# Cross-attention with a top-2 expert layer: loop entry reordered, third expert tile split by columns, expert sums stored when needed

**Profile.** One profiled execution on the slowest core, in us unless ns is written; L12 is line 12 of the kernel. 1 busy time (PEld: TensorE's weight loads), 2 busy tenths in 40 slices (PEclk: granted clock), 3 DMA queues, 4 the chain that ended last, 5 costly groups with the idle time before them and its releaser, 6 DMA issues.

```text
span 314.7 us, 5242 instructions
## 1 busy us (share of the span) xinstructions
PE 237.5 (75%) x1793; PEld 155.8 (50%) x1793; DVE 186.5 (59%) x648; ACT 67.5 (21%) x143; POOL 96.4 (31%) x152
## 2 busy tenths in 40 slices
PE   0877898989989999899897997421120768999970
PEld 0644544657566566575663654220010655786840
DVE  5545263696595766965747639368899670045152
ACT  2201503313324143133240150000000004532200
POOL 3750201055142430621604204410000058026563
PEclk9999997999999999999999589555555555999996
DMA  7240200031050050310300403220008714101330
GB/s 228 64 140 20 53 0 2 2 109 49 0 190 0 21 170 0 103 67 2 133 2 0 135 0 109 75 86 0 1 2 290 278 44 113 47 35 67 85 110 26
DMA packets 20120, 22.48 MB, mean 71 GB/s; under 512 B 3934, under 2 KB 18524, under 8 KB 20092
## 3 DMA queue, kind: packets, MB, share of 16 engines
q1 hardware_dynamic: 17564, 17.15, 17.0%
q0 software_dynamic: 1296, 3.80, 3.9%
q10 hardware_dynamic: 1232, 1.18, 1.2%
HBM read 11.25 MB, written 10.88 MB: 70 GB/s over the span
## 4 chain that ended last, share of the span: by engine, by line
PE 56%; DVE 24%; issue 7%; POOL 6%; DMA 3%; ACT 2%; SPq 1%; DVEq 0%; POOLq 0%; ACTq 0%
PE bank_a L1134 18%; PE t_ps L1134 14%; PE n_ps L1134 12%; PE bank_b L1134 10%; DVE junk L1003 4%; DVE neg_max L753 3%; DVE k_quads L742 2%; DVE recip_rows L772 2%; POOL state_table L505 2%; DMA bias_rows<-in_L_xattn_wv_bias 1%; DVE z L804 1%; POOL out L513 1%; PE bank_a L1137 1%; POOL rs_y L522 1%; DMA state_rows<-state_table,target_row 1%
## 5 line engine op out<-in xcount | busy, mean ns | idle before, releaser
L591 ACT ACTIVATE probs<-t_ps 77x512 f32<-77x512 f32 x64 | 32.7, 590 | 49.6 <-PE t_ps L1134 49.6
L416 POOL TENSOR_TENSOR rs<-mv,eps 128x2 f32<-128x2 f32 x16 | 3.7, 231 | 125.1 <-DVE mv L794 78.0
L772 DVE RECIPROCAL recip_rows<-bank_b 128x256 f32<-128x256 f32 x15 | 26.4, 1757 | 24.5 <-PE bank_b L1134 21.6
L753 DVE TENSOR_REDUCE neg_max<-n_ps 128x8 f32<-128x616 f32 x32 | 25.3, 791 | 17.8 <-PE n_ps L1134 17.8
L1134 PE MATMUL n_ps<-k_quads,q_t 64*128 64x308 f32 x128 | 25.9, 481 | 0.0
L490 POOL DMA_INDIRECT xe<-z_table,source_row x6 | 6.3, 1058 | 50.7 <-DVE target_row L1079 49.5
L1134 PE MATMUL t_ps<-xe_t,w_sb 128*128 128x320 f32 x64 | 20.7, 489 | 1.0 <-ACT b_t L656 1.0
L1134 PE MATMUL n_ps<-w_sb,probs 128*128 128x256 f32 (+1 forms) x96 | 21.4, 381 | 0.0
L1134 PE MATMUL n_ps<-counts,same_expert 128*128 128x3 bf16 x16 | 3.0, 187 | 22.5 <-DVE junk L1003 22.5
L1134 PE MATMUL t_ps<-q_t,k_quads 32*77 32x256 f32 x256 | 19.5, 422 | 0.0
L1134 PE MATMUL t_ps<-addend_t,add_rows_of 125*77 125x256 bf16 x128 | 17.9, 286 | 1.2 <-ACT addend_t L624 1.0
(11 more groups left out here) (249 smaller groups left out, 444.8 us busy)
## 6 DMA issues: line engine op xcount, KB each, us to landing
w_sb<-in_L_ffn_W SPq DMA_DIRECT2D x4, 1024.0 KB, 9.2
x_in<-in_x SPq DMA_DIRECT2D x8, 256.0 KB, 2.7
z_table<-z SPq DMA_DIRECT2D x8, 256.0 KB, 2.2
state_table<-z SPq DMA_DIRECT2D x8, 256.0 KB, 2.5
state_table<-x_beta SPq DMA_DIRECT2D x8, 256.0 KB, 2.8
out<-base SPq DMA_DIRECT2D x8, 256.0 KB, 3.0
state_table<-state_rows SPq DMA_DIRECT2D x1, 640.0 KB, 3.3
mask_in<-in_mask_BxSxS_ik SPq DMA_DIRECT2D x8, 77.0 KB, 3.0
```

Of the source, the lines that this page charges most:

```text
L416: nc.gpsimd.tensor_tensor(rs[:], mv[:, :, 1], eps[:], ALU.add).then_inc(added, 1)
L591: nc.scalar.activation(probs[0:SK, g, j].rearrange("k s q -> k (s q)"), t_ps[0:SK, j], ACT.Exp).then_inc(e_exp, 1)
L753: V.tensor_reduce(neg_max[:, t, g], n_ps[:, :, 0:J * SK].rearrange("p i (m k) -> p i m k", k=SK), AX.X, ALU.max, negate=True).then_inc(s_m ...
L772: V.reciprocal(recip_rows[:], bank[:, S:2 * S]).then_inc(s_recip, 1)
```

**Starting point.**

| what | before |
|---|---|
| time, median of 3 runs | 315.23 us |
| profiled execution, own time | 316.41 us |
| its span, instructions | 314.7 us, 5242 |
| TensorE matmul busy | 237.5 us (75%) |
| VectorE busy | 186.5 us (59%) |
| ScalarE busy | 67.5 us (21%) |
| GpSimd busy | 96.4 us (31%) |
| maxima of one part of the row scores | 791 ns, 32 of them |
| one part of the row scores (4 in the entry) | starts at 19.41, 21.46, 23.53 and 26.44 us |
| weight loads of one third y tile (64 rows) | 3.21 us |
| TensorE busy from 32 to 60 us | 25.18 of 28.00 us |

**Task.**

```python
# x (8, 256, 256), ctx (8, 77, 256), mask (8, 256, 77); 16 heads of 16; 8 experts, F = 1024
def reference(x, ctx, mask, ...):
    x = x + xattn(layernorm(x), ctx, ctx, mask)
    return x + ffn(layernorm(x))
def xattn(query, key, value, mask):
    q, k, v = heads(query @ wq + bq), heads(key @ wk + bk), heads(value @ wv + bv)
    scores = where(mask == 0, -1e9, q @ k.T / sqrt(16))
    return softmax(scores) @ v  @ wo + bo
def ffn(h):                       # N = 2048 tokens
    logits = h @ Wr + br
    top_vals, top_idx = top_k(logits, 2);  w = softmax(top_vals)
    # each expert takes its cap = 320 tokens of largest weight
    xe = h[tok];  h1 = gelu(xe @ W1[e] + b1[e]);  y = h1 @ W2[e] + b2[e]
    out = h;  out[tok] += y * gate
    return layer_norm(out) * gamma + beta
```

**Modification.** Entry of the pipeline (batches 0 and 1): the transposition of the bias rows moves from the start of TensorE's program to behind the first context, and goes to `n_ps`; normalised x of batch 0 is transposed between its keys and its values; batch 0's queries go to a bank of `t_ps` and no longer wait for keys and values; its row scores alternate between `n_ps` and two banks of `t_ps`; the value bias, its add on VectorE and the keys and values of batch 1 move behind the row scores. GpSimd's constants for the addends wait for the first normalised x. x has three buffers, and the third load is issued at the start. In the expert stage the 64-row tile of y is accumulated as two column groups, even f in PSUM partitions 0 to 63 and odd f in 64 to 127, and VectorE adds both. An expert's sums are scattered to the state table only if another expert follows; the first expert's output scatters come after the gather for the second.

```diff
-        x_in = sb("x_in", [P, 2, T, D])
+        x_in = sb("x_in", [P, 3, T, D])
...
+        def q_bank(b):
+            return t_ps[:, 0] if b == 0 else bank_a
+
+        def n_banks(b, k):
+            return t_ps[:, 2:4] if b == 0 and k % 2 == 1 else n_ps
...
             def load_x(b):
-                wait(sp, s_xbo, b - 1)
-                wait(sp, s_xn, b - 1)
+                wait(sp, s_xbo, b - 2)
+                wait(sp, s_xn, b - 2)
...
             load_ctx(1)
+            load_x(2)
...
                     load_ctx(b + 3)
-                    load_x(b + 3)
+                if exists(b + 4) and b + 4 > 2:
+                    load_x(b + 4)
...
                 if b == -2:
+                    pool.wait_ge(s_xn, 1)
                     addend_constants()
...
             def position(i):
                 for m in range(NM):
-                    if m < NM - 1:
-                        scatter_state(i, i % 2, m)
                     row_scale(i, m)
                     if m == 0:
-                        if i == 0:
-                            for p in range(2):
-                                pool.wait_ge(st_out[p], 16 * B // 2)
                         wait(pool, out_done, 16 * NM * i)
                     scatter_out(i, i % 2, m)
...
             def enter(i):
-                scatter_state(i - 1, (i - 1) % 2, NM - 1)
+                if i > 1:
+                    for m in range(NM):
+                        scatter_state(i - 1, (i - 1) % 2, m)
                 pool.wait_ge(state_done, 16 * NM * i)
                 pool.wait_ge(s_y, NM * i)
                 gather_state(i, i % 2)
+                if i == 1:
+                    for p in range(2):
+                        pool.wait_ge(st_out[p], 16 * B // 2)
+                    for m in range(NM):
+                        scatter_out(0, 0, m)
...
-            position(0)
+            for m in range(NM):
+                scatter_state(0, 0, m)
+                row_scale(0, m)
             enter(1)
...
-            act.wait_ge(bias_ps, 1)
-            nc.scalar.copy(bias_t[:], bank_a[:, 0:3 * G]).then_inc(bias_ok, 1)
...
                     ctx_and_quarter(b + 2)
+                if b == -2:
+                    act.wait_ge(bias_ps, 1)
+                    nc.scalar.copy(bias_t[:], n_ps[:, 0, 0:3 * G]).then_inc(bias_ok, 1)
+                if b < 0:
+                    xn_transposed(b + 2)
+                if exists(b + 2):
                     values(b + 2)
...
-                if b == -1:
-                    dve.wait_ge(bvo_ps, 1)
-                    dve.wait_ge(ld_bo, 16)
-                    V.tensor_tensor(bvo_bc[:], t_ps[:, 0, 0:D], bo_bc[:], ALU.add).then_inc(bvo_ok, 1)
...
-                if exists(b + 2):
+                if exists(b + 2) and b != -1:
                     front_k(b + 2)
                 if exists(b + 1):
                     largest(b + 1, 3)
                     split_max(b + 1)
+                if b == -1:
+                    front_k(1)
+                    dve.wait_ge(bvo_ps, 1)
+                    dve.wait_ge(ld_bo, 16)
+                    V.tensor_tensor(bvo_bc[:], n_ps[:, 1, 0:D], bo_bc[:], ALU.add).then_inc(bvo_ok, 1)
...
-                    V.tensor_tensor(y_b2[0:rows, m], y_ps[m][0:rows],
-                                    b2_bc[0:rows, par], ALU.add).then_inc(e_y, 1)
+                    if rows == P // 2:
+                        V.tensor_tensor(y_b2[0:rows, m], y_ps[m][rows:P], b2_bc[rows:P, par], ALU.add).then_inc(e_part, 1)
+                        dve.wait_ge(e_part, i + 1)
+                        V.tensor_tensor(y_b2[0:rows, m], y_ps[m][0:rows], y_b2[0:rows, m], ALU.add).then_inc(e_y, 1)
+                    else:
+                        V.tensor_tensor(y_b2[0:rows, m], y_ps[m][0:rows],
+                                        b2_bc[0:rows, par], ALU.add).then_inc(e_y, 1)
...
-            pe.wait_ge(ld_bias_rows, 48)
             pe.wait_ge(pool_const, 2)
-            tr(bank_a[:, 0:3 * G], bias_rows[:, :], ident[0:3 * G, 0:3 * G]).then_inc(bias_ps, 1)
             pe.wait_ge(act_const, 1)
+            def biases():
+                pe.wait_ge(ld_bias_rows, 48)
+                tr(n_ps[:, 0, 0:3 * G], bias_rows[:, :], ident[0:3 * G, 0:3 * G]).then_inc(bias_ps, 1)
...
                 if b == 0:
+                    front_xn(0)
                     pe.wait_ge(ld_wv, 16)
...
                 if b == 0:
                     pe.wait_ge(ld_wq, 16)
-                pe.wait_ge(e_k, G * min(b + 1, B))
-                pe.wait_ge(e_v, min(b + 1, B))
+                else:
+                    pe.wait_ge(e_k, G * min(b + 1, B))
+                    pe.wait_ge(e_v, min(b + 1, B))
...
-                    pe.wait_ge(s_max, 4 * b + k)
+                    wait(pe, s_max, k - 1 if b == 0 else 4 * b + k)
...
-                if b == -1:
-                    value_bias()
...
                     front_ctx(b + 2)
+                if b == -2:
+                    biases()
...
+                if b == -1:
+                    front_xn(1)
                 if exists(b + 1):
                     scores(b + 1, 2)
-                if exists(b + 2):
+                if exists(b + 2) and b != -1:
                     front_kv(b + 2)
                 if exists(b + 1):
                     scores(b + 1, 3)
+                if b == -1:
+                    front_kv(1)
...
                     addend_transposed(b + 1)
+                if b == -1:
+                    value_bias()
...
-                                ins = mm(y_ps[m][0:rows], hidden[:, f, at:at + rows],
-                                         w2_sb[:, par, f], start=f == 0, stop=f == KF - 1)
+                                if rows == P // 2:
+                                    ins = mm(y_ps[m][f % 2 * rows:(f % 2 + 1) * rows], hidden[:, f, at:at + rows],
+                                             w2_sb[:, par, f], start=f < 2, stop=f >= KF - 2)
+                                else:
+                                    ins = mm(y_ps[m][0:rows], hidden[:, f, at:at + rows],
+                                             w2_sb[:, par, f], start=f == 0, stop=f == KF - 1)
```

More of the change, by code:

```diff
@@ L217, in xattn_moe @@
             "ld_bias_rows", "ld_wk", "ld_wv", "ld_wq", "ld_wo", "ld_bo", "ld_rest"))
-        ld_x, ld_mask, ld_ctx = ([sem(f"{n}{p}") for p in range(2)] for n in ("ld_x", "ld_mask", "ld_ctx"))
+        ld_x = [sem(f"ld_x{p}") for p in range(3)]
+        ld_mask, ld_ctx = ([sem(f"{n}{p}") for p in range(2)] for n in ("ld_mask", "ld_ctx"))
         ld_bias, ld_w1, ld_w2 = ([sem(f"{n}{p}") for p in range(2)] for n in ("ld_bias", "ld_w1", "ld_w2"))
@@ L256, in xattn_moe @@
         state_done, out_done = sem("state_done"), sem("out_done")
+        e_part = sem("y_part_ok")
         s_sum, d_bn, d_mv, d_add, d_rs, d_cent = (sem(n) for n in (
@@ L286, in load_x @@
             def load_x(b):
-                wait(sp, s_xbo, b - 1)
-                wait(sp, s_xn, b - 1)
-                sp.dma_start(x_in[:, b % 2], x_by_tile[b]).then_inc(ld_x[b % 2], 16)
+                wait(sp, s_xbo, b - 2)
+                wait(sp, s_xn, b - 2)
+                sp.dma_start(x_in[:, b % 3], x_by_tile[b]).then_inc(ld_x[b % 3], 16)
             def load_mask(b):
@@ L427, in residual_input @@
                 wait(pool, e_x2, b - 1)
-                pool.wait_ge(ld_x[b % 2], 16 * (b // 2 + 1))
-                nc.gpsimd.tensor_tensor(x_bo[:, b % 2], x_in[:, b % 2],
+                pool.wait_ge(ld_x[b % 3], 16 * (b // 3 + 1))
+                nc.gpsimd.tensor_tensor(x_bo[:, b % 2], x_in[:, b % 3],
                                         bvo_bc[:].unsqueeze(1).to_broadcast([P, T, D]), ALU.add).then_inc(s_xbo, 1)
@@ L554, in positions_from @@
                         positions_from(i + 1)
-                    pool.wait_ge(state_done, 16 * (NM * i + NM - 1))
                     pool.wait_ge(out_done, 16 * NM * (i + 1))
@@ L566, in _ @@
             n_active = pool.value_load(order_i[0:1, E:E + 1], min_val=2, max_val=E)
-            position(0)
+            for m in range(NM):
+                scatter_state(0, 0, m)
+                row_scale(0, m)
             enter(1)
             positions_from(2)
-            pool.wait_ge(state_done, 16 * (NM + NM - 1))
             pool.wait_ge(out_done, 16 * NM * 2)
@@ L634, in _ @@
                     z_transposed(b - 1)
-                if exists(b + 2):
+                if exists(b + 2) and b >= 0:
                     xn_transposed(b + 2)
@@ L690, in front_stats @@
             def front_stats(b):
-                dve.wait_ge(ld_x[b % 2], 16 * (b // 2 + 1))
+                dve.wait_ge(ld_x[b % 3], 16 * (b // 3 + 1))
                 for t in range(T):
-                    V.bn_stats(bn1[:, t], x_in[:, b % 2, t]).then_inc(s_bn1, 1)
+                    V.bn_stats(bn1[:, t], x_in[:, b % 3, t]).then_inc(s_bn1, 1)
                 dve.wait_ge(ld_mask[b % 2], 16 * (b // 2 + 1))
@@ L718, in front_xn @@
                 for t in range(T):
```

(26 more changed lines are left out.)

**After the run.** Run time went down by 3.0%.

The changed kernel takes 305.24 us (median of 4 runs, 304.37 to 306.81) against 314.28 us for the kernel before beside it: ratio 0.970, 95% interval 0.963 to 0.977, or 9.0 us faster. The prediction was 307.6 us, between 304.0 and 311.0.

What follows compares the result with a forecast made beforehand. Two serial stretches were taken to set the end: the entry up to the first transposed scores, and GpSimd's scatters and gathers at the end. Sum: 315.2 - 4.7 (entry) - 2.9 (end) = 307.6 us, range 304.0 to 311.0.

Steps and rivals of the forecast that it cites:

- The entry's part: Entry, up to the first transposed scores: they begin at about 25.8 us instead of 30.51, 4.7 us gained.
- the end's: Experts' end, GpSimd's scatters and gathers: last output scatter at 307.0 us instead of 309.87, 2.9 us gained.
- Two pairs of banks for the row scores: Entry, row scores alternating with their maxima: a turn falls from 2.07 us to some 1.2 us, four times.
- The query product no longer waits for the keys: Entry, TensorE: the query product no longer waits for the expanded keys and comes at 12.3 us instead of 14.23.
- Holding GpSimd back while x is normalised: Entry: normalising x takes 0.73 us without GpSimd's constants, 2.70 beside them; x is ready early, transposed before the values.
- The value bias: End of the entry: the value bias, moved there, adds 1.1 us against the gains.
- The forecast order: End, GpSimd: first expert's last state scatter, without output scatters before it, starts near 287.5 us instead of 292.04.
- The second expert's first scale: End, GpSimd: three output scatters, 1.35 us each, stand before the second expert's scale, which comes to 298.4 us.
- The state scatters that drop out of this expert: End, second expert on GpSimd: two state scatters drop out, towards a last output scatter at 307.0 us.
- Column groups nearly halve the tile on TensorE: End, TensorE: column groups halve the 3.7 us of each third tile.
- The way to the other side: Delayed output scatters cost the second expert 4 us; late value bias and contention eat the entry's gain: about 316.5 us.
- the earlier transposition of the context: Entry, TensorE: context transposed before the bias rows land at 7.50 us, worth about 1.1 us to the keys.

**Why the prediction was right.**

The prediction's time, 307.6 us, was 2.4 us too long; direction and range held. **The main cause of the measured 9.0 us is the loop entry.** With the entry's change alone, the kernel gained 6.5 us over the kernel before, and in the profiles the first transposed scores moved from 30.51 us to 23.25 us there (23.72 us with the whole change). The main loop and the routing behind it keep that gain: in the changed kernel the routing still begins 6.6 us earlier (199.97 instead of 206.55 us), though the stretch between took 174.3 to 177.8 us in the profiles of the kernels with one thing put back, so this shows it only to some 2 us.

That the sum came this near is in part luck. It was taken from 315.2 us, and the kernel before took 314.28 beside the changed one; the gain was forecast as 7.6 us and measured as 9.0. The entry's part was 2.1 us too small and the end's 0.8 too large, and these partly cancel.

- **Two pairs of banks for the row scores.** The prediction put a turn of 2.07 us, from one part of the scores to the next, down to 1.2, four times. The parts' score products now start at 16.25, 17.34, 19.05 and 20.15 us, 1.3 us apart; before they started at 19.77, 21.84, 23.90 and 26.81, so the third turn was 2.91, with the keys and values of batch 1 in it, which now come behind the parts. From the first part's score product to the transposed scores it is 7.47 us instead of 10.74. With one pair put back, the kernel took 309.35 us, and 4.3 us of the 9.0 went: the largest single piece.
- **The query product no longer waits for the keys.** Forecast to start at 12.3 us, it started at 12.22. With its old bank back, the kernel took 307.37 us, the product waited 1.59 us for the expanded keys, and 2.8 us of the gain went. The two pieces overlap: either one, put back, leaves TensorE idle in the entry, and work behind the wait then ran at half speed.
- **Holding GpSimd back while x is normalised.** The prediction named it as a reason for the early query product. Normalising does take 0.73 us instead of 2.70 with it. Without the hold, TensorE had the keys to work on until shortly before, and waited 0.70 us; against a run in which the context landed as early, the transposed scores came 0.65 us later, and the time, 305.20 us, can't show so little. So the step holds, but is worth less than 1 us, and only as far as the context lands early. The Trainium skill, "SBUF — State Buffer", section "Who interferes with whom", says that a VectorE operation in a two-port mode and a GpSimd operation shut each other out for a whole instruction. The trace agrees that the two slow each other: 2.70 us beside GpSimd's memset and selects, 1.65 us beside its later constants, 0.73 us alone; no run here shows which mode the operation ran in.
- **The entry was under-sized, 4.7 us forecast and 6.8 measured.** The terms that the prediction names (1.9 for the product's start, four turns of 0.87, less 1.1) come to 4.3, so 0.4 of its 4.7 has no term. Two terms were mis-sized. The value bias was counted with 1.1 us behind the row scores; TensorE does it while ScalarE copies the addend (until 23.53 us), and the scores start at 23.72, so it cost 0.2 at most. And the prediction gave the query product no change in length from 3.75 us; it took 2.98 us in the profile of the changed kernel, 0.8 less. One was left out: before, the value bias stood between the query product and the row scores, and from the product's end to the first score product it is now 1.05 us instead of 1.79.
- **The shorter query product is the clock's doing, and in part chance.** TensorE rose to its full clock in the middle of it, at 14.41 us (18.82 in the kernel before); in the other kernels with the same entry up to there it rose between 11.01 and 13.45 us. A still shorter product brings nothing: with the column groups put back it was done at 13.36 us, yet the score products began at 16.29, because VectorE does the second batch's statistics before it takes the queries.
- **The end was over-sized, 2.9 us forecast and 2.1 measured** (first y product to last output scatter: 35.27 to 33.16 us). The forecast order held: the last state scatter of the first expert moved ahead of the output scatters, and the second expert's sums no longer wait for the gather. Two terms of the chain behind it were too short. The second expert's first scale, which waits for the three delayed output scatters to be issued, was put 23.8 us after the first y product begins (298.4 against 274.6 us) and came after 24.1 us (291.39 against 267.33). And from that scale to the last output scatter 8.6 us were forecast, where it took 9.70 before and takes 9.10. The state scatters that drop out of this expert do save 1.19 us between its first two output scatters, but 0.59 are lost again at the third tile: its scale now waits 0.92 us for VectorE (298.51 us) instead of 0.34, and VectorE's second add of 0.42 us for the column groups stands ahead of it.
- **The two halves of the end need each other.** With the old order of scatters and column groups kept, y came early but its sum waited 2.26 us for the gather, and the stretch took 35.94 us, more than the 35.30 us with neither half. With the new order and one column group it took 33.86 us. So of 2.1 us, about 1.4 belong to the order, and 0.7 to the column groups on top of it.
- **Column groups nearly halve the tile on TensorE, as forecast**: its weight loads fell from 3.21 to 1.49 us and all three tiles of an expert from 10.77 to 9.05 us. The Trainium skill, "TensorEngine Tiling (Array Packing)", section "Theoretical Speedup", gives up to 2 times for a small dimension of at most 64, here the 64 rows of the stationary side. The trace agrees for this tile: 1.72 us less of the 3.7 us that the prediction counted.
- **The way to the other side** (delayed scatters and contention eat both gains, 316.5 us) did not happen. The delay is there but short: GpSimd takes the second expert's first scale 0.9 us after VectorE has it ready (290.47 to 291.39 us). A wait until the delayed scatters have landed doesn't show: the next output scatter begins 0.80 us after its rows are done, and it was 0.84 us before the change (301.59 to 302.43 us), when the earlier scatters had been issued ten microseconds before.

What stays open: none of the runs prices the earlier transposition of the context or the third x buffer by itself. The keys started at 7.90 us instead of 8.95, so the former is worth about 1 us by the trace; in other runs with this entry it was 7.15 to 7.51 us, as the context landed earlier. Why TensorE's clock rose when it did is open too, and the kernel before has one profile only.

**What to carry to other kernels.**

Look at a pipeline's entry by itself: where the loop behind it keeps its main engine busy, most of what is won there can reach the end, as it did here, and a second buffer from banks that are idle just then was the best single step. At an end ruled by one engine's queue, first ask what its next dependent request stands behind: the faster tile brought nothing until the order of the scatters was changed.

**What the runs showed of the hardware.**

- Idle time in the entry could cost more than itself. With one pair of banks, TensorE was busy for 0.52 of 2.00 us, and the next 3 us ran at a granted clock of 0.50 (1.2 GHz), with 1.40 us for scores that take 0.79. One such stretch alone did not do it: with the column groups put back, TensorE was busy for 0.55 us from 14 to 16 us, and the scores behind took 0.79.
- A granted clock of 1.00 at the start of a trace can mean that nothing was recorded. The record of the clock begins, each time with 2.4 GHz, at 18.82 us in the kernel before and 14.41 us in the changed kernel; what lies ahead reads 1.00 too, but matmuls there took up to twice as long. The eight matmuls of the query product took 3.75 us where they ended ahead of the first entry (the kernel before, and with the queries in the bank of the keys: 19.33 us), and 1.89 us where they began behind it (with the column groups put back: 11.10 us; with one pair of banks: 11.01 us). The changed kernel's product lies across the entry: the share ahead at the pace of 3.75 us and the rest at that of 1.89 us make 2.98 us, as measured. Where there is no record, the durations have to be read.
- Ahead of the rise TensorE had been busy all of the time from 8 to 14 us in the changed kernel; in the kernel before it was busy for 1.53, 2.00 and 1.47 us of the three 2-us stretches from 8 to 14 us.
- The first context landed between 5.98 and 6.73 us in runs whose program is the same up to there; the keys began 1.2 us behind it each time.
